# Scores in halves of 64 keys, feed-forward parts as full passes at the jump, and the first two turned features copied by ScalarE, in a decoder layer on one Trainium2 core

## Chip, cores and metric

The kernel runs on 1 core of one Trainium2 chip. The metric is the device time of one execution in microseconds, the median of several runs. Everything is computed in f32.

## What is computed

One decoder layer on x of 4 batches x 1024 rows x 256 features, with a context of 77 rows for each batch:

```python
x = x + attn(layernorm(x), wq, wk, wv, wo)                  # 16 heads of 16
x = x + xattn(layernorm(x), ctx, Wq, Wk, Wv, Wo, bo)        # 16 heads of 64, 77 keys
x = x + ffn(layernorm(x), Wr, br, W1, b1, W2, b2)           # one of 8 experts for each batch

# attn, for each head; qn and kn are the squared norms of q and k
diff_sq = maximum(qn + kn - 2 * q @ k.T, 0)
denom   = maximum((1 - qn) * (1 - kn), 1e-6)
cosh    = maximum(1 + 2 * diff_sq / denom, 1)
out     = softmax(-arccosh(cosh)) @ v
```

Since exp(-arccosh(z)) = z - sqrt(z * z - 1), the kernel never forms an exponential here. It computes z for each pair of query and key as one product of prepared features of 18 numbers a head, takes the root, and sums over the keys.

## The kernel before, in words

**The work of a batch.** A batch goes through a front (normalisation, q, k and v, features, turning the features so that they lie on partitions), the attention over 64 quads, the cross-attention over 8 tiles of 128 rows, and the feed-forward. The front of batch b + 1 runs inside the end of batch b, and the feed-forward of batch b runs beside the attention quads of batch b + 1. So batch 0's quads have no feed-forward beside them, batches 1 to 3 have, and the feed-forward of batch 3 stands alone at the end.

**A quad** (q from 0 to 63) is four heads, 512 queries and 128 keys. `scores(q)` (from L1280) makes four products on TensorE, one for each head j: the stationary operand is kT on the rows 32j to 32j + 17 with 128 columns (the keys), the moving operand is qT of the same rows with 512 columns, and the result goes to a PSUM bank of its own: banks 0 and 1, and the pair 2, 3 or 4, 5 in turn. An f32 product is two passes on the array, each with a weight load of its own. ScalarE squares bank 0 (L532; banks 0 and 1 in every fourth quad), VectorE takes bank 1 (L889, L896) and the pair (L891), GpSimd squares the pair (L416), ScalarE takes the root of all four (L540), and `weigh(q)` (L1316) adds the products of the weights and v into bank 6: four products on all 128 rows with 32 columns each. Quad q + 1's scores wait until banks 0 and 1 have been read (`squared`, `z_second`) and the pair of quad q - 1 (`z_pair`). At the start of each half of a head group L1312 opens the sum with a product of Gm, a 128 x 128 matrix for each of four head groups that comes from `front_gmat` (L1224) and VectorE (L744).

**The order of TensorE's work** is written out by hand. `batch(b)` makes Gm, calls `scores(0)` and `beside(0)`, and then takes a branch on a flag in memory (`pe.If(fast == 0)`, recorded at L1441): the general path for inputs whose norms are low, or the fast one, which is far away in the instruction stream since the general path lies between. This is the jump. In the fast path each q does `scores(q)`, then the sums of one quad (batch 0) or of two quads at every second q (batches 1 to 3), then `beside(q)`. `beside` does the parts of the feed-forward of the batch before at the places in `hidden_slots` and `Y_AT`: `hidden_slots(0)` is (0, 1, 2, 3), so four parts at quad 0, ahead of the jump. Part s is `hidden_part` (L1242): a product of 128 rows x 128 hidden features with 512 columns of xT, which `hidden_beside` always asks for in 4 groups of 32 columns. Two parts make one product of the hidden layer; of the parts 0 to 3 ScalarE reads the first product (L523) and VectorE the second (L758), and the parts of quad 1 wait for both. The waits that stand ahead of the parts of quad 0 are those for the last Gm (`g_ready`) and for the bias (`b1_out`).

**The turned features.** `front_turns` (L1209) goes through 16 turns, each four transposes of 128 x 128 into one of four PSUM banks (`turn_place`), so turn n waits for the copy of turn n - 4 out of its bank (`after_turned`). ScalarE copies the even turns (`front_turned`, L513), VectorE the odd ones (L733). VectorE's queue has `front_features` and `front_low` (L718 to L727) ahead of its first copy and the flag (L738, L739) between turns 7 and 9. ScalarE's has the copies of v (L507) ahead. Gm of a batch's third group and the scores of quad 0 wait for turns up to the last.

Of the kernel before, what the change touches and what calls it, by code (L numbers as in the profile page):

```python
# [13 lines left out]
P = 128  # L14
# [5 lines left out]
def decoder_layer(nc, x, ctx_in, wq, wk, wv, wo, Wq, Wk, Wv, Wo, bo, Wr, br, W1, b1, W2, b2, out):  # L20
# [3 lines left out]
    S = 32  # L24
# [3 lines left out]
    E, _, FF = W1.shape  # L28
    T = N // P
    CT = C // P  # L30
    G = H // 4
    GP = G // 2
    QW = 512
# [5 lines left out]
    PT = -(-NKEY // P)  # L39
# [3 lines left out]
    NF = D + 2  # L43
# [4 lines left out]
    with ctx:  # L48
# [44 lines left out]
        kT = kq[:, 0:G * N].rearrange("p (g n) -> p g n", g=G)  # L93
        qT = kq[:, G * N:2 * G * N].rearrange("p (g n) -> p g n", g=G)
# [86 lines left out]
        def x_piece(t, i):  # L181
            return PS[:, (4, 5, 7 if t else 4)[i], :]

        def x_place(t):
            return PS[:, 3 if t == T - 2 else 6, 0:C]

# [7 lines left out]
        def hidden_slots(q):  # L194
            return ((0, 1, 2, 3), (4, 5), (6,), (7,))[q] if q < 4 else (q + 3, q + 4) if q < 28 and q % 2 else ()

        def hidden_place(f):
            return PS[:, 6 if f == 1 else 7, :]
# [25 lines left out]
        def by_vector(q):  # L224
# [4 lines left out]
            x_in=16, presets=2, f_stats=1, f_std=1, f_xhat=T, f_tr=TH, f_xt=TH,  # L229
            qk=TH, v=T, squares=TH, qk_out=TH, norm=TH, shrink=TH, scales=TH, v_out=T,  # L230
            nlow=1, nlowT=1, flag=1, scaled=2,
            turned=4 * G, turn_s=2 * G, turn_v=2 * G, gmat=G, g_ready=G,
            scored=QUADS, squared=QUADS, z_second=by_vector(QUADS), z_pair=QUADS, z_sq_pair=QUADS,
            z_sq_second=by_vector(QUADS), rooted=QUADS, pv=QUADS,
            acc_out=HALVES, inverse=HALVES, shared=HALVES, o_ready=2 * GP - 1 + 4,
# [19 lines left out]
        def after(eng, name, n, b):  # L255
            assert 0 < n <= PER[name]
            eng.wait_ge(sem[name], PER[name] * b + n)
# [18 lines left out]
        def turn_place(n):  # L276
            return PS[:, (6, 7, 2, 3)[n % 4], :]

        def after_turned(eng, n, b):
            after(eng, "turn_s", (n + 1) // 2, b)  # L280
            if n >= 2:
                after(eng, "turn_v", n // 2, b)

        def pair_banks(p):
            return PS[:, 2 + 2 * (p % 2):4 + 2 * (p % 2), :]
# [156 lines left out]
        def _(act):  # L442
# [65 lines left out]
                                   ACT.Copy).then_inc(sem["v_out"], 1)  # L508

            def front_turned(b):  # L510
                for n, (w, g, half) in list(enumerate(TURNS))[0::2]:
                    after(act, "turned", n + 1, b)
                    act.activation((qT, kT)[w][:, g, half * 512:(half + 1) * 512], turn_place(n), ACT.Copy  # L513
                                   ).then_inc(sem["turn_s"], 1)
# [146 lines left out]
        def _(dve):  # L661
# [66 lines left out]
                                  norms[:, :, 1, :, :].rearrange("p t g j -> p t (g j)"), -1.0, 1.0, ALU.mult, ALU.add)  # L728

            def front_turned(b, half):  # L730
                for n, (w, g, _) in list(enumerate(TURNS))[half * 2 * G + 1:(half + 1) * 2 * G:2]:
                    after(dve, "turned", n + 1, b)
                    dve.tensor_copy((qT, kT)[w][:, g, half * 512:(half + 1) * 512], turn_place(n)  # L733
                                    ).then_inc(sem["turn_v"], 1)
# [339 lines left out]
        def _(pe):  # L1074
# [173 lines left out]
            def hidden_beside(b, s):  # L1248
                if s % 2 == 0:
                    f = s // 2  # L1250
                    if f == 0:
                        after(pe, "b1_out", 1, b)
                    elif f == 2:
                        after(pe, "h_act", 1, b)
                        after(pe, "h_dve", 1, b)
                    elif f > 2:
                        after(pe, "h_act" if f % 2 else "h_dve", (f + 1) // 2, b)
                hidden_part(b, s, hidden_place(s // 2), 4)

            def hidden_done(b):  # L1260
                after(pe, "w2_in", PER["w2_in"], b)
# [21 lines left out]
            def batch(b):  # L1283
                def scores(q):
                    g, qh, kt = q // T % G, q // (T * G), q % T
                    if q == 0:
                        after_turned(pe, 4 * G, b)
                        after(pe, "v_out", T, b)
                        after(pe, "qk_out", TH, b)
                        if b:  # L1290
                            after(pe, "b1_out", 1, b - 1)
                    if q == 1:
                        after(pe, "g_ready", 2 if b else 1, b)
                    if q >= 1:
                        after(pe, "squared", q, b)
                        if not second_by_scalar(q - 1):
                            after(pe, "z_second", by_vector(q), b)
                    if q >= 2:
                        after(pe, "z_pair", q - 1, b)
                    for j, bank in ((0, 0), (1, 1), (2, pair_bank(q)), (3, pair_bank(q) + 1)):  # L1300
                        mm = pe.matmul(PS[:, bank, :], kT[j * S:j * S + NF, g, kt * P:(kt + 1) * P],  # L1301
                                       qT[j * S:j * S + NF, g, qh * QW:(qh + 1) * QW], start=True, stop=True)
                    mm.then_inc(sem["scored"], 1)

                def weigh(q):
# [185 lines left out]
                for t in range(3, T):  # L1491
                    if t == TH:
                        after(pe, "xt", TH, b)
                    x_scores(t, range(3))
                    if t < T - 1:
                        x_turn(t - 1, range(1))
                    x_scores(t, range(3, 4))
                    if t == T - 1:
                        x_weigh(t - 2, range(4, PT))
                    x_turn(t - 1, range(3) if t == T - 1 else range(1, 3))  # L1500
                    x_weigh(t - 1, range(4) if t == T - 2 else range(PT))
                after(pe, "shifted", T, b)
                x_turn(T - 1)
                if b + 1 < B:
# [78 lines left out]
```

## Time and profile before

| | us |
|---|---|
| median of 3 runs | 1399.27 (1398.98 to 1400.58) |
| the profiled execution | 1400.48 |
| its span, first to last instruction | 1398.6 |
| TensorE busy (passes) | 1345.8, 96% |
| VectorE busy | 1029.0, 74% |
| ScalarE busy | 864.0, 62% |
| GpSimd busy | 617.8, 44% |
| mean granted TensorE clock | 0.991 of full speed |

A span is what the profiler recorded between the first and the last instruction; the execution's own time is a little longer. In the rows below PE is TensorE's passes, PEld its weight loads, DVE VectorE, ACT ScalarE, POOL GpSimd, SP the queue that issues DMAs. Times of starts are microseconds from the span's start. The quads of batch 0 start at 91.4, those of batch 1 at 389.9, of batch 2 at 717.4, of batch 3 at 1042.7. Busy time of passes that run side by side counts once in a sum, and the mean of one is longer than its share.

### The profile page before, as it was taken

To read this page: it belongs to the slowest core of one execution; us is meant where nothing else is said; L and a number is where in the kernel's file an instruction comes from. 1 tells how busy PE (TensorE), PEld (TensorE's weight loads), DVE (VectorE), ACT (ScalarE), POOL (GpSimd) and SP (SyncE) were. 2 spreads that over 40 slices of the span, in tenths; PEclk is the share of its full clock that TensorE was granted. 3 is DMA by queue.
4 is the path that set the end of the run, shared out by engine and by line. 5 is a ranking of instruction groups with operands and counts; after the bars stand their busy time and mean duration, and the time that the engine had idled before them with its cause. 6 is when DMAs were issued, how large, how long until landed. Compare 5 with 4: busy or idle time off the path is not lost.

```text
span 1398.6 us, 23927 instructions
## 1 busy us (share of the span) xinstructions
PE 1345.8 (96%) x9744; PEld 682.8 (49%) x9744; DVE 1029.0 (74%) x1576; ACT 864.0 (62%) x900; POOL 617.8 (44%) x334
## 2 busy tenths in 40 slices
PE   7999999899999999999999999999999999999979
PEld 5672222487732233377652233368772233358737
DVE  1568999778758888777867878877868788967721
ACT  4539998633458888832448888842438888853310
POOL 1118898400148778600128867810107876930010
PEclk9999999999999999999999999999999999999989
DMA  6830000000300000010030000010040000000010
GB/s 172 270 124 1 2 1 1 2 0 1 128 12 1 2 1 16 2 46 1 6 133 1 1 2 16 2 47 0 1 138 2 1 1 16 1 17 1 1 64 30
DMA packets 38554, 44.24 MB, mean 32 GB/s; under 512 B 5633, under 2 KB 35545, under 8 KB 38425
## 3 DMA queue, kind: packets, MB, share of 16 engines
q1 hardware_dynamic: 38425, 42.48, 9.3%
q8 instruction: 86, 1.41, 0.4%
q14 instruction: 43, 0.35, 0.1%
HBM read 28.18 MB, written 14.29 MB: 30 GB/s over the span
## 4 chain that ended last, share of the span: by engine, by line
PE 84%; ACT 5%; issue 5%; DVE 4%; POOL 2%; DMA 0%; ACTq 0%; SPq 0%; DVEq 0%
PE PS L1301 16%; PE PS L1316 13%; PE PS L1388 10%; PE PS L1425 10%; PE PS L1269 8%; PE PS L1242 8%; PE PS L1180 4%; PE PS L1411 2%; PE PS L1312 2%; ACT arena_t L532 2%; PE PS L1329 2%; PE PS L1224 2%; ACT arena_t L540 2%; PE PS L1209 1%; PE PS L1095 1%
## 5 line engine op out<-in xcount | busy, mean ns | idle before, releaser
L416 POOL TENSOR_TENSOR arena_t<-arena_t 128x1024 f32<-128x1024 f32 x256 | 556.3, 2177 | 306.1 <-DVE arena_t L891 303.5
L540 ACT ACTIVATE arena_t<-arena_t 128x2048 f32<-128x2048 f32 x256 | 487.9, 1909 | 1.3 <-POOL arena_t L416 0.6
L891 DVE TENSOR_SCALAR arena_t<-PS 128x1024 f32<-128x1024 f32 x256 | 311.0, 1215 | 18.7 <-PE PS L1301 18.6
L1301 PE MATMUL PS<-kq 18*128 18x512 f32 x2048 | 292.6, 640 | 22.5 <-ACT arena_t L532 12.6
L532 ACT ACTIVATE arena_t<-PS 128x512 f32<-128x512 f32 (+1 forms) x256 | 181.0, 707 | 133.7 <-PE PS L1301 129.6
L1316 PE MATMUL PS<-arena_t,v_aug 128*32 128x512 f32 x2048 | 253.5, 599 | 2.8 <-ACT arena_t L540 2.8
L889 DVE TENSOR_SCALAR arena_t<-PS 128x512 f32<-128x512 f32 x192 | 131.8, 686 | 95.6 <-PE PS L1301 94.3
L1301 PEld LDWEIGHTS PS<-kq 18*128 18x128 f32 x2048 | 80.7, 183 | 210.6 <-issue 117.5
L392 POOL MEMSET arena_a<- 128x3328 f32 (+1 forms) x8 | 14.7, 1834 | 306.1 <-PE PS L1425 253.3
L1425 PE MATMUL PS<-arena_m,arena_a 128*128 128x256 f32 (+1 forms) x640 | 144.8, 380 | 0.4
L1388 PE MATMUL PS<-arena_m,x_xT 128*128 128x308 f32 x512 | 141.4, 424 | 2.5 <-DVE arena_t L957 2.5
L599 ACT ACTIVATE arena_a<-PS 128x512 f32<-128x512 f32 (+1 forms) x96 | 46.1, 524 | 153.8 <-PE PS L1411 153.6
L1316 PEld LDWEIGHTS PS<-arena_t,v_aug 128*32 128x32 f32 x2048 | 54.2, 109 | 171.4 <-issue 122.6
L896 DVE TENSOR_TENSOR arena_t<-arena_t 128x512 f32<-128x512 f32 x192 | 134.2, 699 | 0.0
L1242 PE MATMUL PS<-x_xT,arena_w 128*32 128x512 f32 (+1 forms) x832 | 124.9, 609 | 3.9 <-DMA arena_w<-in_L_ffn_W_dram 3.9
L1425 PEld LDWEIGHTS PS<-arena_m,arena_a 128*128 128x128 f32 (+1 forms) x640 | 119.0, 190 | 17.3 <-ACT arena_a L599 1.9
L1269 PE MATMUL PS<-arena_w,arena_a 128*32 128x256 f32 (+1 forms) x1664 | 121.6, 381 | 0.0
L1388 PEld LDWEIGHTS PS<-arena_m,x_xT 128*128 128x128 f32 x512 | 95.2, 190 | 36.4 <-DVE arena_t L957 4.1
L1269 PEld LDWEIGHTS PS<-arena_w,arena_a 128*32 128x32 f32 (+1 forms) x1664 | 69.7, 116 | 66.7 <-issue 37.7
L605 ACT ACTIVATE arena_t<-arena_t 128x1232 f32<-128x1232 f32 x32 | 39.4, 1231 | 61.9 <-DVE arena_t L957 61.8
L1242 PEld LDWEIGHTS PS<-x_xT,arena_w 128*32 128x32 f32 (+1 forms) x832 | 33.4, 117 | 85.9 <-issue 77.3
L964 DVE TENSOR_REDUCE psumr<-arena_t 128x16 f32<-128x1232 f32 x32 | 45.7, 1428 | 31.4 <-ACT arena_t L605 31.4
(118 smaller groups left out, 1240.8 us busy)
## 6 DMA issues: line engine op xcount, KB each, us to landing
arena_m<-m_cols_dram SPq DMA_DIRECT2D x4, 1232.0 KB
arena_m<-n_rows_dram SPq DMA_DIRECT2D x4, 1152.0 KB
arena_w<-in_L_ffn_W_dram SPq DMA_DIRECT2D x4, 1024.0 KB, 8.9
arena_w<-in_L_ffn_W_dram SPq DMA_DIRECT2D x4, 896.0 KB, 5.1
m_cols_dram<-kq SPq DMA_DIRECT2D x4, 616.0 KB, 6.3
n_rows_dram<-kq SPq DMA_DIRECT2D x8, 308.0 KB
m_cols_dram<-arena_t SPq DMA_DIRECT2D x4, 616.0 KB, 6.6
n_rows_dram<-arena_t SPq DMA_DIRECT2D x8, 308.0 KB
```

Of the source, the lines that this page charges most:

```text
L416: pool.tensor_tensor(zt, zt, zt, ALU.mult).then_inc(sem["z_sq_pair"], 1)
L532: act.activation(root[:, q % NBUF, 0:n * QW], PS[:, 0:n, :].rearrange("p j q -> p (j q)"), ACT.Square, bias=1.0).then_inc(sem["squared"], 1)
L540: act.activation(root[:, q % NBUF, :], root[:, q % NBUF, :], ACT.Sqrt, bias=-1.0).then_inc(sem["rooted"], 1)
L889: dve.tensor_scalar(z_second, PS[:, 1, :], 0.0, 1.0, ALU.max, ALU.add).then_inc(sem["z_second"], 1)
L891: dve.tensor_scalar(root[:, q % NBUF, 2 * QW:4 * QW], PS[:, pair_bank(q):pair_bank(q) + 2, :].rearrange("p j q -> p (j q)"), 0.0, 1.0, ALU ...
L896: dve.tensor_tensor(z_second, z_second, z_second, ALU.mult).then_inc(sem["z_sq_second"], 1)
L1242: mm = pe.matmul(bank[j * n:(j + 1) * n, :], W1_sb[:, c, ft * P + j * n:ft * P + (j + 1) * n], xT[:, c, half * 512:(half + 1) * 512], star ...
L1269: last = pe.matmul(place[j * n:(j + 1) * n, :], hT[:, f, t * P + j * n:t * P + (j + 1) * n], W2_sb[:, f, :], start=(f == 0), stop=(f == FT ...
L1301: mm = pe.matmul(PS[:, bank, :], kT[j * S:j * S + NF, g, kt * P:(kt + 1) * P], qT[j * S:j * S + NF, g, qh * QW:(qh + 1) * QW], start=True, ...
L1316: mm = pe.matmul(acc[j * S:(j + 1) * S, :], v_aug[:, kt, 4 * g + j, :], root[:, q % NBUF, j * QW:(j + 1) * QW], start=False, stop=(kt == T ...
L1388: last = pe.matmul(PS[:, i, 0:4 * NK], xT[:, c, t * P:(t + 1) * P], Mb[:, c, 4 * i * NK:4 * (i + 1) * NK], start=(c == 0), stop=(c == CT - 1))
L1425: last = pe.matmul(x_place(t), pT[0:n, t % 2, k, :], Nb[0:n, k, :], start=(k == 0), stop=(k == PT - 1))
```

## The change

1. From the third quad of each batch (q > 1) each score product of 128 keys becomes two of 64 keys. The first goes to partitions 0 to 63 of its bank, the second to 64 to 127.
2. The four feed-forward parts at quad 0, ahead of the jump, are made with all 128 columns at once in place of 4 groups of 32.
3. ScalarE copies turn 1 as well as the even turns, VectorE the odd ones from 3 on. The counts of the two semaphores follow (`turn_s` 9 and `turn_v` 7 a batch in place of 8 and 8), and TensorE's waits are worked out from them.
4. The number 4 in two calls of the cross-attention gets the name AHEAD.

```diff
-            turned=4 * G, turn_s=2 * G, turn_v=2 * G, gmat=G, g_ready=G,
+            turned=4 * G, turn_s=2 * G + 1, turn_v=2 * G - 1, gmat=G, g_ready=G,
...
+        def turned_by_scalar(n):
+            return n == 1 or n % 2 == 0
+
         def after_turned(eng, n, b):
-            after(eng, "turn_s", (n + 1) // 2, b)
-            if n >= 2:
-                after(eng, "turn_v", n // 2, b)
+            by_scalar = sum(turned_by_scalar(i) for i in range(n))
+            after(eng, "turn_s", by_scalar, b)
+            if n > by_scalar:
+                after(eng, "turn_v", n - by_scalar, b)
...
             def front_turned(b):
-                for n, (w, g, half) in list(enumerate(TURNS))[0::2]:
+                for n, (w, g, half) in enumerate(TURNS):
+                    if not turned_by_scalar(n):
+                        continue
                     after(act, "turned", n + 1, b)
...
             def front_turned(b, half):
-                for n, (w, g, _) in list(enumerate(TURNS))[half * 2 * G + 1:(half + 1) * 2 * G:2]:
+                for n, (w, g, _) in list(enumerate(TURNS))[half * 2 * G:(half + 1) * 2 * G]:
+                    if turned_by_scalar(n):
+                        continue
                     after(dve, "turned", n + 1, b)
...
-                hidden_part(b, s, hidden_place(s // 2), 4)
+                hidden_part(b, s, hidden_place(s // 2), 4 if s >= len(hidden_slots(0)) else 1)
...
                     for j, bank in ((0, 0), (1, 1), (2, pair_bank(q)), (3, pair_bank(q) + 1)):
-                        mm = pe.matmul(PS[:, bank, :], kT[j * S:j * S + NF, g, kt * P:(kt + 1) * P],
-                                       qT[j * S:j * S + NF, g, qh * QW:(qh + 1) * QW], start=True, stop=True)
+                        n = P // 2 if q > 1 else P
+                        for keys in range(0, P, n):
+                            mm = pe.matmul(PS[keys:keys + n, bank, :],
+                                           kT[j * S:j * S + NF, g, kt * P + keys:kt * P + keys + n],
+                                           qT[j * S:j * S + NF, g, qh * QW:(qh + 1) * QW], start=True, stop=True,
+                                           skip_group_check=n < P)
                     mm.then_inc(sem["scored"], 1)
```

## Rows read from the trace of the kernel before

**Rows 1.** The page: totals of the engines, and the chain that ended last.

```profile
PE 1345.8 (96%) x9744; PEld 682.8 (49%) x9744; DVE 1029.0 (74%) x1576; ACT 864.0 (62%) x900; POOL 617.8 (44%) x334
...
PE 84%; ACT 5%; issue 5%; DVE 4%; POOL 2%; DMA 0%; ACTq 0%; SPq 0%; DVEq 0%
```

**Rows 2.** Windows of batches 0 and 2: us; busy PE, PEld, DVE, ACT, POOL; clock, DMA, GB/s.

```profile
110.00:200.00 90.00, 82.99 (x632) 18.62 (x624) 82.98 (x106) 87.79 (x75) 79.98 (x37) 1.00 0.01 1
...
724.00:916.00 192.00, 190.67 (x1796) 58.45 (x1796) 155.47 (x206) 163.19 (x137) 147.55 (x75) 1.00 0.01 4
```

**Rows 3.** TensorE's waits, 724 to 916 us; L532 from 110 to 200 us.

```profile
PE PS L1301 <- ACT arena_t L532: 1.3, 3, 0.7
...
L532 ACT ACTIVATE arena_t<-PS x37: 588/612/1057, 112.3 to 199.3; 128x512 f32<-128x512 f32 x28, 128x1024 f32<-128x1024 f32 x9
```

**Rows 4.** TensorE's timeline in batch 2: start, us, line, operands, count.

```profile
770.45 1.14 PE L1301 MATMUL PS<-kq 18*128 18x512 f32 x8
771.52 1.93 PE L1242 MATMUL PS<-x_xT,arena_w 128*32 128x512 f32 x16
773.37 1.14 PE L1301 MATMUL PS<-kq 18*128 18x512 f32 x8
```

**Rows 5.** Instructions of L1301 and L1242 in batch 2: ns, least/median/most.

```profile
L1301 PE MATMUL PS<-kq x352: 587/634/692, 746.2 to 877.1; 18*128 18x512 f32 x176
...
L1242 PEld LDWEIGHTS PS<-x_xT,arena_w x160: 106/110/110, 747.3 to 802.5; 128*32 128x32 f32 x160
L1242 PE MATMUL PS<-x_xT,arena_w x160: 592/592/617, 747.3 to 803.0; 128*32 128x512 f32 x160
```

**Rows 6.** TensorE's timeline around the jump of batches 2, 1 and 3.

```profile
718.44 3.64 PE L1242 MATMUL PS<-x_xT,arena_w 128*32 128x512 f32 x32
723.21 1.14 PE L1301 MATMUL PS<-kq 18*128 18x512 f32 x8 [1.13 <-issue]
...
734.49 1.14 PE L1301 MATMUL PS<-kq 18*128 18x512 f32 x8
...
390.97 3.64 PE L1242 MATMUL PS<-x_xT,arena_w 128*32 128x512 f32 x32
395.99 1.14 PE L1301 MATMUL PS<-kq 18*128 18x512 f32 x8 [1.37 <-issue]
...
409.17 1.14 PE L1301 MATMUL PS<-kq 18*128 18x512 f32 x8
...
1043.76 3.64 PE L1242 MATMUL PS<-x_xT,arena_w 128*32 128x512 f32 x32
1048.41 1.14 PE L1301 MATMUL PS<-kq 18*128 18x512 f32 x8 [1.01 <-issue]
```

**Rows 7.** Weight loads on the timeline of batch 2.

```profile
771.51 0.16 PEld L1242 LDWEIGHTS PS<-x_xT,arena_w 128*32 128x32 f32 x8 [0.76 <-issue]
```

**Rows 8.** The branch of L1441, batch 2's and all four; VectorE's last Gm.

```profile
L1441 PEldq COMPARE_BRANCH  x1: 3696/3696/3696, 719.3 to 719.3; - x1
...
L1441 PEldq COMPARE_BRANCH  x4: 3582/3772/3867, 92.5 to 1044.7; - x4
...
717.48 0.29 DVE L744 TENSOR_TENSOR Gm<-PS,neg_block 128x128 f32<-128x128 f32 x1 [1.50 <-PE PS L1224]
```

**Rows 9.** Window after the jump of batch 1; columns as in rows 2.

```profile
396.00:402.90 6.90, 6.90 (x44) 1.59 (x44) 3.29 (x5) 2.16 (x4) 2.27 (x1) 0.75 0.01 2
```

**Rows 10.** Timeline of the turns ahead of batch 2.

```profile
702.00 2.35 PE L1209 MATMUL PS<-ident,arena_a 128*128 128x128 f32 x20
...
702.63 0.60 ACT L513 ACTIVATE kq<-PS 128x512 f32<-128x512 f32 x1
...
703.51 0.60 ACT L513 ACTIVATE kq<-PS 128x512 f32<-128x512 f32 x1 [0.28 <-PE PS L1209]
...
704.01 1.28 DVE L733 COPY kq<-PS 128x512 f32<-128x512 f32 x2
...
704.84 1.50 PE L1209 MATMUL PS<-ident,arena_a 128*128 128x128 f32 x12 [0.49 <-DVE kq L733]
...
84.59 1.50 PE L1209 MATMUL PS<-ident,arena_a 128*128 128x128 f32 x12 [0.50 <-DVE kq L733]
```

More of the change, by code:

```diff
@@ L182, in x_piece @@
             return PS[:, (4, 5, 7 if t else 4)[i], :]
+        AHEAD = 4
         def x_place(t):
@@ L1498, in batch @@
                     if t == T - 1:
-                        x_weigh(t - 2, range(4, PT))
+                        x_weigh(t - 2, range(AHEAD, PT))
                     x_turn(t - 1, range(3) if t == T - 1 else range(1, 3))
-                    x_weigh(t - 1, range(4) if t == T - 2 else range(PT))
+                    x_weigh(t - 1, range(AHEAD) if t == T - 2 else range(PT))
                 after(pe, "shifted", T, b)
```

## The prediction

> **What bounds the kernel now.** I read the page's totals and chain of waits first. TensorE is busy for 96% of the span and carries 84% of the chain that ended last; 5% of that chain is "issue", time in which it waited for nothing that the profile shows [rows 1]. So a change pays where TensorE is the last to be ready, or where that issue time sits. The windows tell the batches apart. In the middle of batch 2 TensorE is busy for 190.7 of 192 us, ScalarE for 163.2. In batch 0 there is no feed-forward of an earlier batch to do beside attention, and there ScalarE is full, 87.8 of 90 us, and TensorE is not [rows 2]. TensorE's waits agree: in 192 us of batch 2 it stood three times, 1.3 us together [rows 3]. Batches 1 to 3 have the same structure, so their attention loop runs at TensorE's pace and batch 0's at ScalarE's.
>
> TensorE's timeline gives the pace: a score group of 8 passes (4 heads, two passes for each f32 product) begins at 770.45, the next group of another shape at 771.52, and the next scores at 773.37 [rows 4]. A score group thus holds the engine for 1.07 us. What is that made of? A pass of the first wave lasts 692 ns and one of the second 587 [rows 5]: the first also waits for its own weights, so a visible load of 128 columns is 105 ns. For groups of 32 columns the same difference is 617 - 592 = 25 ns [rows 5]. A wave of passes over 512 columns takes 0.429 us: 32 passes of L1242 in groups of four take 3.64 us, less one first pass (0.617) and its stagger (0.02), over seven waves [rows 6]. What is left of the 1.07, 1.07 - 0.105 - 2 x 0.429 = 0.107 us, passes before a group of another shape begins.
>
> **Part 1, scores by halves of 64 keys.** It takes out 4 products of 128 columns and puts in 8 of 64, for 62 quads of a batch: 16 passes and 16 loads in place of 8 and 8. Bytes, banks and readers stay, and the semaphore is still on the last product. First, do the halves run side by side? The trace shows row groups side by side (scores, 8 passes in 1.14 us) and column groups side by side (L1242, on all rows), not both at once [rows 4, 5]. Both halves of a row group stream the same queries; the four groups of L1242 also stream one and the same operand at full pace. I take it that they do. Then a visible load of 64 columns lies between 25 ns (32 columns) and 105 (128); in proportion 52, a gain of 53. Against it stands the start of more tiles. Eight loads of 109 ns take 0.16 us in all, so loads of successive tiles start up to (0.16 - 0.11)/7 = 7 ns apart [rows 5, 7]; the last of 8 tiles starts 7 x 7 = 49 ns after the first, that of 4 tiles 21 ns, a loss of 28. Net 25 ns a score group. TensorE is last in all but 3 of the 62 quads of batches 1 to 3 [rows 3]: 3 x 59 x 0.025 = 4.4 us. In batch 0 ScalarE covers it and I take nothing; were that cover gone, it would be 62 x 0.025 = 1.6. Bounds: 53 ns each if the later starts cost nothing (-9.4 us), and 28 ns lost each if the load is no shorter (+5.0). Queues: no engine but TensorE gets instructions here. In the jump's quads (0 and 1) the old form stays.
>
> A rule speaks against this part. The Trainium skill's page "TensorE: Matmul & The Clock Gate" (Part 3, what overlaps) says that a weight load runs beside a matmul in flight only where the row group differs, and the two halves share one. In the trace L1242's four column groups share all rows, and eight of their loads lie within 0.16 us, beside passes of 592 ns [rows 5, 7]; so here the trace speaks against the rule.
>
> **Part 2, long passes at the jump.** In batches 1 to 3 quad 0 has four feed-forward parts of 8 passes of 32 columns; they become two passes of 128 columns each, 8 passes in all for 32. TensorE's work hardly changes: eight waves of 0.429, a load of 105 for 25. What changes is when the sequencer gets through. In batch 2 the parts run from 718.44; the branch of L1441 begins at 719.3, when three waves, 12 of the 32 passes, have begun (the third at 718.44 + 0.025 + 2 x 0.429 = 719.32), and takes 3.70 us (3.58 to 3.87 over four batches) [rows 8]. The passes are out at about 722.08, the next scores begin at 723.21, after 1.13 us of issue [rows 6]. With 8 passes the sequencer need not wait for room: 20 passes were still to start when it reached the branch, and now the whole tail is 8. What then holds it back is the wait for the last Gm, ready at 717.48 + 0.29 = 717.77 [rows 8]. So the branch begins between 717.8 and 718.5 and ends between 721.5 and 722.2. The parts end, with the 0.107 for another shape, at 718.44 + 0.105 + 8 x 0.429 + 0.107 = 722.08. The branch is hidden or nearly so, and the scores of quad 1 start about 1.1 us sooner. Batch 1 by the same sum: 390.97 + 3.64 = 394.61 for 395.96 (1.35 us), for batch 3 1047.40 for 1048.38 (0.98) [rows 6]; the starts after the jump are the rows' less 0.03, since the first pass shows that much after its load. Together 3.4 us.
>
> Batch 1 has more. After its idle 1.37 us the granted clock fell: 0.75 over the next 6.9 us, that is the 1.2 GHz level for about half of them [rows 9]. From the first pass of quad 1 to that of quad 5 it takes 409.17 - 395.99 = 13.18 us, batch 2 734.49 - 723.21 = 11.28 [rows 6]: 1.9 us. Batches 2 and 3 idled for 1.13 and 1.01 us and kept the 2.4 GHz level; with the idle time gone I expect batch 1 to keep it too. Part 2 is 5.3 us; bounds 2.5 (the branch ends 0.3 late in each batch and the clock falls) and 5.6. What is late next: VectorE's copy of the second feed-forward product comes at the same place after the parts and is awaited by the parts of quad 1, which now follow more closely; I count under 0.1 a batch. Batch 0 has no parts there, and its jump stays.
>
> **Part 3, the turned features.** 16 banks of transposes go through four PSUM banks, so turn 5 needs the copy of turn 1. VectorE makes it, after five small operations, only at 704.01, as the first of two copies until 705.29; TensorE did 20 transposes from 702.00 at 0.109 each ((2.35 - 0.27)/19) and would go on at 704.18, but goes on at 704.84 [rows 10]. With the change ScalarE copies turns 0, 1, 2, 4 and so on; it has free time between 703.23 and 703.51, its copies last 0.60, so turn 1 is copied by about 703.75 and turn 2 by 704.25, ahead of turn 6 (704.18 + 0.44 = 704.62). VectorE then begins with turn 3 at 704.01, ready at 704.70, needed at 705.05. The stall of 0.66 us goes, and the next is not late. It occurs in each of the four fronts (batch 0: the same gap): 2.6 us; bounds 1.3 and 2.8. The constant AHEAD is a name for 4 and costs nothing.
>
> **The sum.** 4.4 + 5.3 + 2.6 = 12.3 us. The profiled execution took 1400.5 us around a span of 1398.6; the median of the runs is 1399.3, 1.2 below it. So 1388.2 for an execution like the profiled one, and **1387.0** for the median.
>
> **The rivals.**
> (a) The halves' weight loads go one after the other within a row group: no visible load is saved, and the time is 1391.4; with the later starts on top, 1396. For it: no row has both kinds of tile at once. Against: column groups load side by side.
> (b) The branch cannot start sooner, because the sequencer is held by something else than room, such as the score group ahead. Then part 2 gives nothing: 1392.3. Against: it reached the branch with 20 passes still to start, more than the 16 that the scores of quad 0 and the new parts hold together.
> (c) **Slower.** The two halves of a row group take turns on the array. Each score group then takes two waves more, 0.86 us: 177 x 0.86 = 152 us in batches 1 to 3. In batch 0 a quad would hold TensorE for 1.07 + 0.86 and its sums' 0.025 + 2 x 0.429 + 0.107, 2.92 us, where 36 quads now take 87.0, 2.42 each [rows 3]: 62 x 0.5 = 31 more. With the gains of parts 2 and 3 that is 1399.3 + 183 - 7.9 = 1574. The place is the score groups, and it decides from 45 ns a group (7.9/177) on. The rule quoted in part 1 would bring exactly this; against it stand the four column groups of L1242.
> (d) Later starts cost nothing, the full 53 ns: 1382.0.
> (e) The change does not do what it says in part 3: ScalarE's queue makes turn 2 late instead, and 2.6 us stay: 1389.6.
>
> **How the numbers follow.** Forecast 0.62, (a) 0.14, (b) 0.07, (c) 0.04, (d) 0.09, (e) 0.04. The range 1381.0 to 1394.0 holds the forecast with the bounds of parts 2 and 3, (a) without its worst end, (b), (d) and (e). A measurement of this kernel can tell about 0.2% (2.8 us) from no change. Faster by more: 0.93; within: 0.03 (parts of (a) and (b) together); slower: 0.04, which is (c).
>
> **What would show it.** In the changed profile: score groups of 16 passes, first wave some 50 ns longer than the second rather than 105, and 1.045 us from their start to the next group's; 2.90 for 2.93 us between scores of batches 1 to 3, with ScalarE's idle time there slightly smaller; 8 passes of 128 columns at the jump, the branch beginning before they do and no issue time before quad 1; the granted clock at its upper level through batch 1's start; no gap after 20 transposes. A score group above 1.12 us, an idle stretch still there at the jump, or a new gap at turn 6 or 7 would prove a part wrong.

## The result and the profile after

The changed kernel takes 1387.78 us (median of 4 runs, 1386.19 to 1392.22) beside 1399.12 for the kernel before. The ratio is 0.992, with a 95% interval of 0.990 to 0.994. A repeat of the comparison, among the experiments below, gave 0.9924 (0.9905 to 0.9943). That is 11.3 us less, for 12.3 foretold.

The profile's page of the kernel after, profiled in an execution of 1392.22 us: the span, the totals of the engines, the chain that ended last.

```profile
span 1390.4 us, 27743 instructions
...
PE 1336.3 (96%) x11656; PEld 667.7 (48%) x11656; DVE 1029.1 (74%) x1572; ACT 865.9 (62%) x904; POOL 619.4 (45%) x334
...
PE 80%; POOL 6%; DVE 5%; ACT 4%; issue 4%; DMA 1%; ACTq 0%; SPq 0%; POOLq 0%; DVEq 0%
```

TensorE has 9.5 us less to do and 1,912 passes more [rows 1]; it is still the bound. This execution was the longest of the four. Its TensorE timeline shows why, in a place that the change doesn't touch: the transposes at the start (L1178) were reached late.

```profile
60.15 3.65 PE L1178 MATMUL PS<-ident,arena_w 128*128 128x128 f32 x16 [5.34 <-issue]
```

The same idle time was 1.1 us in the profiled execution of before, and from 1.0 to 3.2 in the others of this study. From quad 0 of batch 0 to the end, the trace of before has 1398.6 - 91.4 = 1307.2 us and that of after 1390.4 - 95.5 = 1294.9: 12.3 less.

Where did it come from? The starts of quads 0, 1, 2, 5 and 63 cut each batch into stages. In us, before and after:

| | quad 0 to 1 | 1 to 2 | 2 to 5 | 5 to 63 | 63 to the next batch |
|---|---|---|---|---|---|
| batch 0 | 5.08, 5.50 | 4.69, 4.11 | 9.90, 8.78 | 145.94, 146.00 | 132.87, 132.39 |
| batch 1 | 6.06, 4.70 | 4.79, 2.93 | 8.43, 8.34 | 174.50, 173.18 | 133.70, 132.99 |
| batch 2 | 5.81, 4.70 | 2.95, 2.92 | 8.35, 8.35 | 174.51, 173.18 | 133.69, 132.99 |
| batch 3 | 5.70, 4.70 | 2.95, 2.92 | 8.35, 8.35 | 174.50, 173.19 | (end) 164.44, 164.70 |

The fourth column is the halves: 1.33 us a batch over 58 quads, 23 ns each. The first is the jump: 3.5 us over three batches. The last is the turned features: 0.7 us for each of the fronts of batches 2 and 3, and 0.48 for that of batch 1, where something else in the changed kernel's trace took 0.2 longer (its transposes themselves are 0.7 shorter there too). The first front stands ahead of quad 0 of batch 0, outside the table. The second column of batch 1 (1.86 us) is what the prediction ascribed to the clock, and it is the part that needed the experiments. Batch 0's first three columns hold 1.3 us less that no part foretold: quads 0 to 5 take 19.67 and 18.39. They vary as much between executions of one kernel, 17.89 and 19.62 in two more of the kernel before.

**The halves in the trace.** TensorE's timeline in batch 2, one line of its weight loads, L1314's passes and loads from 740 to 780 us (ns, least/median/most), and the window and TensorE's waits over quads 2 to 63.

```profile
733.29 1.11 PE L1314 MATMUL PS<-kq 18*64 18x512 f32 x16
734.34 1.92 PE L1331 MATMUL PS<-arena_t,v_aug 128*32 128x512 f32 x16
736.19 1.11 PE L1314 MATMUL PS<-kq 18*64 18x512 f32 x16
```

```profile
733.29 0.23 PEld L1314 LDWEIGHTS PS<-kq 18*64 18x64 f32 x16 [0.84 <-issue]
```

```profile
L1314 PE MATMUL PS<-kq x216: 587/588/638, 739.6 to 779.0; 18*64 18x512 f32 x108
L1314 PEld LDWEIGHTS PS<-kq x208: 127/130/131, 742.0 to 778.6; 18*64 18x64 f32 x104
```

```profile
724.00:912.00 188.00, 186.46 (x2276) 53.43 (x2276) 153.02 (x202) 162.47 (x135) 146.29 (x75) 1.00 0.02 5
```

```profile
PE PS L1314 <- ACT arena_t L541: 1.5, 3, 0.7
```

Sixteen passes take 1.11 us where eight took 1.14 [rows 4]. All eight tiles of a wave run at once, the two halves on the same rows among them. A pass of the first wave lasts 638 ns, one of the second 587: a visible load of 51 ns for 105 [rows 5]. The next group begins 1.05 us after this one, for 1.07. TensorE still waits three times in this stretch, 1.5 us [rows 3]: the gain was not handed to another engine.

**The jump.** TensorE's timeline in batch 2, the branch there and in all four batches, and VectorE's last Gm before it.

```profile
714.42 1.14 PE L1314 MATMUL PS<-kq 18*128 18x512 f32 x8
715.49 3.70 PE L1253 MATMUL PS<-x_xT,arena_w 128*128 128x512 f32 x8
719.12 1.14 PE L1314 MATMUL PS<-kq 18*128 18x512 f32 x8
720.20 1.92 PE L1253 MATMUL PS<-x_xT,arena_w 128*32 128x512 f32 x16
722.05 1.11 PE L1314 MATMUL PS<-kq 18*64 18x512 f32 x16
```

```profile
L1456 PEldq COMPARE_BRANCH  x1: 3357/3357/3357, 714.9 to 714.9; - x1
...
L1456 PEldq COMPARE_BRANCH  x4: 3357/3720/4269, 96.6 to 1037.0; - x4
```

```profile
714.53 0.29 DVE L755 TENSOR_TENSOR Gm<-PS,neg_block 128x128 f32<-128x128 f32 x1 [1.50 <-PE PS L1235]
```

The last Gm is ready at 714.82 and the branch begins 0.07 later, 0.47 us after quad 0's first pass and ahead of the parts; before it began 1.98 after. So it ends at 718.25, the parts end at 719.12, and the line of quad 1's scores has no idle time [rows 6]. In batches 1 and 3 the branch takes 3.69 and 3.75 us, under the 4.2 that there are, and quads 0 to 1 take 4.70 again.

**The turned features.** The timelines of TensorE, ScalarE and VectorE ahead of batch 2.

```profile
699.74 3.66 PE L1220 MATMUL PS<-ident,arena_a 128*128 128x128 f32 x32
```

```profile
700.38 1.58 ACT L522 ACTIVATE kq<-PS 128x512 f32<-128x512 f32 x3
```

```profile
701.76 1.49 DVE L744 COPY kq<-PS 128x512 f32<-128x512 f32 x2
```

ScalarE's first three copies stand in a row, VectorE's first is turn 3, and the transposes run as 32 without the gap after 20 [rows 10].

### The profile page after: what moved, and what is told of

The parts are those of the page before. It is cut to its first block, busy times and chain, and to the rows that moved or that the text cites. A ratio compares the mean times of both kernels' runs of the same rounds, so it can differ in the third digit from the quotient of the medians.

```text
span 1390.4 us, 27743 instructions
## 1 busy us (share of the span) xinstructions
PE 1336.3 (96%) x11656; PEld 667.7 (48%) x11656; DVE 1029.1 (74%) x1572; ACT 865.9 (62%) x904; POOL 619.4 (45%) x334
## 4 chain that ended last, share of the span: by engine, by line
PE 80%; POOL 6%; DVE 5%; ACT 4%; issue 4%; DMA 1%; ACTq 0%; SPq 0%; POOLq 0%; DVEq 0%
PE PS L1314 14%; PE PS L1331 11%; PE PS L1440 10%; PE PS L1403 9%; PE PS L1253 8%; PE PS L1280 8%; POOL arena_t L423 4%; PE PS L1191 4%; PE PS L1426 2%; PE PS L1235 2%; ACT arena_t L541 2%; PE PS L1327 2%; PE PS L1220 2%; PE PS L1200 2%; POOL arena_w L415 2%
## 5 line engine op out<-in xcount | busy, mean ns | idle before, releaser
L1314 PE MATMUL PS<-kq 18*64 18x512 f32 (+1 forms) x4032 | 286.1, 614 | 21.4 <-ACT arena_t L541 17.0
L1314 PEld LDWEIGHTS PS<-kq 18*64 18x64 f32 (+1 forms) x4032 | 61.2, 131 | 208.1 <-issue 112.3
L907 DVE TENSOR_TENSOR arena_t<-arena_t 128x512 f32<-128x512 f32 x192 | 137.0, 713 | 0.0
```

Of the source, the lines that this page charges most:

```text
L907: dve.tensor_tensor(z_second, z_second, z_second, ALU.mult).then_inc(sem["z_sq_second"], 1)
L1314: mm = pe.matmul(PS[keys:keys + n, bank, :], kT[j * S:j * S + NF, g, kt * P + keys:kt * P + keys + n], qT[j * S:j * S + NF, g, qh * QW:(qh ...
```

## The experiments

"The kernel before" is run again beside each. None of these kernels leaves out or changes any of the computation.

**The parts one by one.** Each of the three edits alone on the kernel before.

> Part 1 alone: score products of 64 keys from quad 2 on, with the old jump and the old copies. Theory (a shorter visible load, less later starts, in 59 quads of each of batches 1 to 3): score groups of 1.045 us to the next shape for 1.07, quads 2.90 us apart for 2.93, 4.3 us less than the kernel before (some 1395). Rival (halves help nothing by themselves, the gain of the whole change lies in the jump and the turns): within 1 us of the kernel before. The idle time ahead of quad 1 stays at 1.0 to 1.4 us in batches 1 to 3, and the gap after 20 transposes stays. Open: whether the clock of batch 1 falls after the jump in this execution too.

> Part 2 alone: the four parts at quad 0 as 8 passes of 128 columns. Theory (the branch is reached as soon as the last Gm is ready and is hidden behind the passes): no issue time ahead of quad 1 of batches 1 to 3, 3.4 us less, and 1.9 more where the clock of batch 1 had fallen; 5.3 in all (some 1394). Rival (the clock falls in batch 1 for another reason than the idle time): 3.4 us less and the dip still there. In batch 0 nothing changes.

> Part 3 alone: ScalarE copies turns 0, 1, 2, 4 and so on. Theory: the gap of 0.66 us after 20 transposes goes in each of four fronts, 2.6 us less (some 1396.6). Rival (work after the turns, the bias or the flag, is late anyway): under 1 us less, with a new gap ahead of the Gm products.

| alone | us (before 1399.32) | ratio | in its trace |
|---|---|---|---|
| halves | 1394.16 | 0.9962 (0.9945 to 0.9979) | quads 5 to 63 take 173.18 |
| long parts at the jump | 1395.33 | 0.9971 (0.9959 to 0.9982) | quads 0 to 1 take 4.70; branch at 0.47 |
| turned features | 1396.16 | 0.9975 (0.9964 to 0.9986) | each front 0.68 shorter |

Each trace shows its own part's stage changed by the amount in the table above. By the times alone they bring 5.2, 4.0 and 3.2, 12.3 together, and their intervals are nearly as wide as themselves. The long parts alone were expected to bring 5.3; 4.0 is within what its interval allows (2.5 to 5.7). The trace resolves what the time can't: the halves' stage gives 4.0 us.

One thing didn't fit. The halves alone keep the old jump, with 1.07 us of idle time in batch 1, and yet its quads 1 to 2 took 2.95:

```profile
396.80 1.14 PE L1303 MATMUL PS<-kq 18*128 18x512 f32 x8 [1.07 <-issue]
397.87 1.93 PE L1242 MATMUL PS<-x_xT,arena_w 128*32 128x512 f32 x16
399.72 1.31 PE L1303 MATMUL PS<-kq 18*64 18x512 f32 x16
```

The turned features alone keep it too, and took 3.75, with the clock at its upper level. So the 4.79 of the kernel before was not simply what an idle stretch costs.

**The change once more.**

> The changed kernel once more, beside its parts on one chip. If the parts are independent its gain is their sum (12.3 us, some 1387). It also looks at the stall of 5.3 us ahead of the first transposes of batch 0's front (at 55 to 60 us), which the profiled execution of the changed kernel had and the one of before had with 1.1 us: theory (it is in no part of the change, and differs from execution to execution): another length here, and all lengths among the part kernels; rival (it belongs to the changed kernel): 5 us here again and 1 us in the kernels with the old code.

1388.88 us, ratio 0.9924 (0.9905 to 0.9943), profiled at a span of 1385.0. Batches 1 to 3 repeat to 0.02 us up to quad 63. The idle time ahead of the first transposes is 2.0 us here for 5.3: it differs between executions of one kernel and doesn't belong to the change.

**Quarters of 32 keys.** Does the law of load and tile starts carry further?

```diff
-                        n = P // 2 if q > 1 else P
+                        n = P // 4 if q > 1 else P
```

> The changed kernel with score products of 32 keys in place of 64 from quad 2 on (16 tiles, 32 passes a group). Theory (visible load falls with the columns, each further tile starts 7 ns later): load 0.025, the last of 16 tiles 0.105 after the first: a group of 1.07 us again, quads of batches 1 to 3 2.93 us apart, the 4 us of the halves gone (some 1392). Rival (later starts cost nothing and only the load counts): groups of 0.99 us, 2.85 between quads, 9 us less than with halves' 2.90 in all from the kernel of before's pace. Rival 2 (one tile more or less is without effect): as the changed kernel.

1400.88 us, ratio 1.001 (1.000 to 1.002), where some 1392 was expected: the whole gain of the change is gone. TensorE's timeline, L1314's passes from 740 to 800 us, and TensorE's timeline in batch 3.

```profile
768.59 1.15 PE L1314 MATMUL PS<-kq 18*32 18x512 f32 x32
769.67 1.93 PE L1253 MATMUL PS<-x_xT,arena_w 128*32 128x512 f32 x16
...
L1314 PE MATMUL PS<-kq x640: 587/598/612, 741.3 to 799.4; 18*32 18x512 f32 x160
...
1048.71 1.91 PE L1253 MATMUL PS<-x_xT,arena_w 128*32 128x512 f32 x11 [0.81 <-issue]
```

The visible load falls again, to 612 - 587 = 25 ns, but a group takes 1.08 us: the last of 16 tiles starts 0.116 us after the first, by the starts of single instructions. Sixteen starts cost more than the shorter load saves. Quads 5 to 63 take 175.61, 42 ns a quad more than with halves, and in batch 0, where ScalarE had covered TensorE's changes, 147.90 for 146.00. Another 1.9 us lies in batch 3's quads 1 to 2, 4.78 us for 2.92: a stall as in batch 1 of before, in another batch. These three make 11 of the 13 us by which this form is slower than the changed kernel; the rest isn't traced.

**The parts at the jump in 2 groups of 64.** How short must the tail be?

```diff
-                hidden_part(b, s, hidden_place(s // 2), 4 if s >= len(hidden_slots(0)) else 1)
+                hidden_part(b, s, hidden_place(s // 2), 4 if s >= len(hidden_slots(0)) else 2)
```

> The changed kernel with the four parts at quad 0 in 2 groups of 64 columns: 16 passes and 16 loads in place of 8 and 8, on the array for the same time. Theory (the sequencer has room ahead of the array for 8 passes with their loads and some more, not for 16 that cannot start before the array changes shape): the branch begins when the parts begin, 1.09 us after the scores of quad 0, as in batch 0, where 16 Gm passes stand ahead of it, and not at 0.47 as in the changed kernel; it then ends 4.5 to 5.1 us after them, and up to 0.4 us of issue comes back a batch. Rival (only the wait for the last Gm holds the branch): 0.47 again and no issue time.

1391.6 us, ratio 0.994 (0.9922 to 0.9958). TensorE's timeline at batch 3's jump:

```profile
1034.71 3.65 PE L1253 MATMUL PS<-x_xT,arena_w 128*64 128x512 f32 x16
1038.69 1.14 PE L1314 MATMUL PS<-kq 18*128 18x512 f32 x8 [0.32 <-issue]
1039.76 2.88 PE L1253 MATMUL PS<-x_xT,arena_w 128*32 128x512 f32 x16
```

The branch begins 1.09 us after quad 0's first pass, that is when the parts do, and its length decides: after 3.31, 3.58 and 3.78 us quads 0 to 1 take 4.66, 4.81 and 5.02. With 16 passes and their 16 loads between the scores and the branch the sequencer stands until the array has turned to the new shape; with 8 and 8 it passes before. That the change of shape is what it waits for is read from the time of 1.09 us, and not shown by a run of its own. Here too quads 1 to 2 of batch 3 are long, 3.91 us.

**Long passes for every part.**

```diff
-                hidden_part(b, s, hidden_place(s // 2), 4 if s >= len(hidden_slots(0)) else 1)
+                hidden_part(b, s, hidden_place(s // 2), 1)
```

> The changed kernel with all 32 feed-forward parts of a batch as passes of 128 columns, not only the four at the jump. Theory (outside the jump the form of a part changes only its visible load, 0.105 for 0.025 us): 15 groups a batch in three batches, 0.08 each, 3.6 us more than the changed kernel (some 1391.5); quads with parts 2.98 us apart, those with sums 2.90. Rival (fewer instructions are a gain everywhere): faster than the changed kernel.

1391.38 us, ratio 0.9935 (0.9917 to 0.9952). Quads 5 to 63 take 173.90, 0.72 more for 12 groups: 60 ns each, not 80. The visible load of 105 takes the place of 25, but in the old form the last of four tiles also started 0.02 us after the first.

**Gm's passes behind batch 0's jump.** Batch 0 has 16 Gm passes where the others have parts.

```diff
-                    if b == 0 and q < G - 1:
-                        front_gmat(b, range(q + 1, q + 2))
+                    if b == 0 and 1 <= q < G:
+                        front_gmat(b, range(q, q + 1))
...
-                        front_gmat(b, range(2, G))
+                        front_gmat(b, range(1, G))
```

> The changed kernel with batch 0's 16 Gm passes of quad 0 taken from ahead of the jump to quad 1 (and those of quads 1 and 2 to 2 and 3). If the sequencer reaches the branch as soon as few instructions stand ahead of it, the branch of batch 0 begins at about the start of quad 0's scores instead of 1.09 us after, and quad 1 starts about 1.1 us sooner; quad 3 then has 2.8 us of TensorE's work in place of 2.3, so 0.5 to 1 us less in all, too little to time. Rival (the branch's length grows where it starts sooner, since something else brings the code at its own time): quad 1 starts no sooner.

1389.62 us, ratio 0.9914 (0.9892 to 0.9937): not told apart from the change. TensorE's timeline, and a window behind the gap (columns as in rows 2):

```profile
94.17 1.14 PE L1314 MATMUL PS<-kq 18*128 18x512 f32 x8
98.09 2.09 PE L1314 MATMUL PS<-kq 18*128 18x512 f32 x8 [2.78 <-issue]
100.11 3.78 PE L1235 MATMUL PS<-v_aug,arena_a 128*128 128x128 f32 x16
...
98.10:104.00 5.90, 5.90 (x32) 4.17 (x40) 2.49 (x4) 0.60 (x1) 3.31 (x2) 0.52 0.01 3
```

The branch now begins 0.87 us ahead of quad 0's scores and quads 0 to 1 take 3.89 for 5.50, but TensorE has nothing to do for 2.8 us, the granted clock behind it is 0.52, its 1.2 GHz level, and the passes take nearly twice as long. Quads 0 to 5 take 18.60 for 18.39.

**Halves in quads 0 and 1 too.**

```diff
-                        n = P // 2 if q > 1 else P
+                        n = P // 2
```

> The changed kernel with halves in quads 0 and 1 too, the only quads left in the old form. If what counts at the jump is only how much stands between the last Gm wait and the branch, 8 more passes in the scores of quad 0 do not move the branch (0.47 us after their start), and quad 0 to quad 1 takes 4.67 us for 4.70, quad 1 to 2 2.90 for 2.93: 0.2 us less in all, too little to time. Rival (16 passes and loads of the scores fill the sequencer's room, and the first code after the jump comes too slowly for 32 instructions): the branch begins later than 0.47 or idle time shows in quad 1, up to 1 us a batch.

1387.08 us, ratio 0.9921 (0.989 to 0.9951), no different from the change. Eight more passes and loads of quad 0 don't delay the branch (0.47 again), and each of these quads is 0.02 to 0.03 us shorter. So the old form in the first two quads protects nothing that shows here.

**The kernel before, looked at twice more,** with no edit, for the stall of batch 1.

> The kernel before, unchanged, for a second profiled execution. The fall of the clock after the jump of batch 1 cost 1.9 us in the first one, and neither kernel with the old jump (halves alone, turns alone) showed it. If it comes with the idle time ahead of quad 1 (1.37 us in the first), it shows where that is longest and not otherwise.

> The kernel before, unchanged, for a third profiled execution: the same question, and the length of the stall ahead of the first transposes of batch 0 (1.1 us in the first), expected to differ between executions of one kernel.

First the profiled execution of before, then the two others: TensorE's timeline behind quad 1's scores of batch 1, the last weight loads of the first and of the second, and two windows of the first (columns as in rows 2).

```profile
397.06 3.76 PE L1242 MATMUL PS<-x_xT,arena_w 128*32 128x512 f32 x16
...
397.00:400.80 3.80, 3.80 (x24) 0.79 (x20) 2.42 (x3) 0.60 (x1) 1.72 (x1) 0.57 0.00 0
397.50:400.70 3.20, 3.20 (x16) 0.58 (x8) 2.10 (x3) 0.28 (x1) 1.61 (x1) 0.50 0.00 0
...
398.90 0.18 PEld L1242 LDWEIGHTS PS<-x_xT,arena_w 128*32 128x32 f32 x2 [0.34 <-issue]
```

```profile
396.69 1.91 PE L1242 MATMUL PS<-x_xT,arena_w 128*32 128x512 f32 x13
398.81 1.05 PE L1242 MATMUL PS<-x_xT,arena_w 128*32 128x512 f32 x3 [0.21 <-issue]
...
398.82 0.14 PEld L1242 LDWEIGHTS PS<-x_xT,arena_w 128*32 128x32 f32 x2 [1.12 <-issue]
```

```profile
397.93 1.91 PE L1242 MATMUL PS<-x_xT,arena_w 128*32 128x512 f32 x13
400.18 1.05 PE L1242 MATMUL PS<-x_xT,arena_w 128*32 128x512 f32 x3 [0.33 <-issue]
```

The clock stays at its upper level in the two others (1.00), after idle times of 1.02 and 1.30 us, and still quads 1 to 2 take 4.20 and 4.32 for 2.95. After 13 of 16 passes TensorE gets no more instructions for a while. In the second execution the branch ended at 395.5 and the next instruction comes 3.3 us later. So there are two things in batch 1 of the kernel before: a second stall, 1.25 to 1.37 us long where it stands alone, and a fall of the clock, which came in one execution of five with the old jump.

In the first execution the two overlap. Its clock is down from 397.5, and the late load comes only at 398.90, so the second stall did not set the fall off; the idle time of 1.37 us at the jump was ahead of it. Sixteen such passes wholly at the lower level take 3.58 us with all their instructions there (batch 2 of the last experiment below), 1.73 more than the usual 1.85. Here the first 0.44 us was at the upper level, so I estimate that the fallen clock alone would have cost some 1.3 us, about as much as the late load alone. Together they cost 1.86, and so either of them without the other would have left most of it.

What is the second stall? In the compiled program I counted TensorE's instructions from the start of its stream, labels left out; no view of the profile shows these counts. The first late one has the same place modulo 256, namely 194, in all six cases: batch 1 of before (three executions) and of the turned features alone, batch 3 of the quarters and of the groups of 64. If the code behind a jump arrives in blocks of 256 instructions, the second block comes some 3.1 to 3.5 us after the branch's end. It is late only if the border between the two blocks lies close behind the landing, the place where TensorE goes on after the jump. Counted from quad 1's first score, the border is 44 instructions away in batch 1 of before, 72 and 100 in batches 2 and 3, and 128, 238 and 92 in the changed kernel. The long parts alone have it at 92 in batch 1, so that run took away the idle time and the stall of the block together and can't tell them apart. The halves alone have it at 76 in batch 1, and there a trace of it shows at full clock: quad 2's scores take 1.31 us for 1.11, and quads 2 to 5 8.47 for 8.34.

**The code moved, and nothing else.** This is the test. TensorE's instructions that are never executed go into the general path of the changed kernel, so that the border lies 44, 8 and 100 instructions behind quad 1's first score in batches 1, 2 and 3.

```diff
                     features_again()
+                    for _ in range((0, 84, 146, 18)[b]):
+                        pe.drain()
```

> The changed kernel with 84, 146 and 18 drain instructions put into TensorE's general path of batches 1, 2 and 3, which is never taken: they are not executed, and only move the code of the fast path. In four profiled executions in which TensorE stalled inside quad 1 after the jump (the kernel before twice or more in batch 1, the turns alone in batch 1, the form with 64 columns in batch 3, the quarters in batch 3) the first instruction that came late stands at one and the same place modulo 256 in the compiled code of TensorE. Theory (code comes in blocks of 256 instructions, the next one some 3.4 us after the branch is done): in batch 1 the border now lies 44 instructions after the first of quad 1's scores, and quad 1 takes 0.6 to 1.2 us longer than 2.92; in batch 2 it lies 8 instructions after it, so the scores themselves are held until 3.4 us after the branch, 7 to 7.6 us after quad 0's start, and quads 0 to 2 take some 2.5 us longer in all; in batch 3 it lies 100 after it and nothing changes. Some 1391.5 in all, more where a clock falls. Rival (the stall comes with the length of the idle time or with the clock, not with the place of the code): quad 0 to 2 as in the changed kernel in all three batches, 4.70 and 2.92.

1393.21 us, ratio 0.9965 (0.9947 to 0.9983) against the kernel before, for 0.992 of the change. Batch 2: TensorE's timeline, its weight loads, and a window of the stretch behind the gap.

```profile
715.54 1.13 PE L1314 MATMUL PS<-kq 18*128 18x512 f32 x4
718.52 2.08 PE L1314 MATMUL PS<-kq 18*128 18x512 f32 x4 [1.85 <-issue]
720.52 3.64 PE L1253 MATMUL PS<-x_xT,arena_w 128*32 128x512 f32 x16
724.10 1.42 PE L1314 MATMUL PS<-kq 18*64 18x512 f32 x16
```

```profile
715.54 0.30 PEld L1314 LDWEIGHTS PS<-kq 18*128 18x128 f32 x4 [0.76 <-issue]
718.52 0.50 PEld L1314 LDWEIGHTS PS<-kq 18*128 18x128 f32 x4 [2.68 <-issue]
```

```profile
718.50:724.10 5.60, 5.58 (x21) 1.10 (x21) 2.42 (x3) 0.60 (x1) 1.56 (x1) 0.50 0.01 3
```

The scores of quad 1 stop after 4 loads and 4 passes, 8 instructions, exactly at the border. They go on at 718.52, 3.4 us after the branch ended at 715.09, and the clock is at its lower level behind the gap, 0.50. From quad 1 to quad 2 it takes 8.56 us for 2.92.

Batch 1, TensorE's timeline and its last late load:

```profile
392.99 1.14 PE L1314 MATMUL PS<-kq 18*128 18x512 f32 x8
394.06 2.33 PE L1253 MATMUL PS<-x_xT,arena_w 128*32 128x512 f32 x16
396.32 1.11 PE L1314 MATMUL PS<-kq 18*64 18x512 f32 x16
...
395.34 0.14 PEld L1253 LDWEIGHTS PS<-x_xT,arena_w 128*32 128x32 f32 x2 [0.27 <-issue]
```

Here the border costs 3.33 - 2.93 = 0.4 us, less than the 1.25 to 1.37 in the kernel before. The branch is out earlier, at 392.27, 0.7 us ahead of quad 1's scores for 0.2, and 395.34 is only 3.1 us later. Batch 3 is as in the changed kernel, 1044.71 for the parts and 1046.56 for quad 2. In batch 1 0.6 to 1.2 us was expected and in batch 2 some 2.5; the fallen clock, which the expectation left out, makes up for much of the rest. The two stalls are 6.0 us together, and the ratios differ by 0.0045, 6.3 us. The block theory stands, and its rival, that the stall belongs to the parts of batch 1 or to what they wait for, falls: only the place of the code was changed.

The Trainium skill's page "Runtime: NRT & Kernel Launch" (Instruction fetch mechanics) says that instructions come in blocks of 16 KiB, 256 instructions, and that a taken branch out of the current window must fetch its target first. The rows agree: a branch of 3.3 to 4.6 us and a stall at the next border of 256. So does the queue of instructions on the profile's page of the changed kernel (packets, MB, share), 16 KB a packet:

```profile
q8 instruction: 101, 1.65, 0.5%
```

## Why the prediction held, and where it didn't

**Part 1, the halves.** Foretold 25 ns a group from 53 (a shorter visible load) less 28 (later starts); measured 23 ns a quad, and the visible load 51 by the prediction's 52. 4.0 us for 4.4. Batch 0 gave nothing, as said: 146.00 for 145.94. That all eight tiles run at once was the assumption; 16 passes in 1.11 us show it, and rivals (a) and (c) are gone. The rule of the Trainium skill's page "TensorE: Matmul & The Clock Gate" (Part 3) that the prediction quotes does not hold for these tiles: the halves' loads, on the same rows, lie within 0.23 us and beside each other's passes. Rival (d) is out too: with 53 ns a group the stage would have shrunk by 3.1 us a batch, not 1.33. The quarters bound this: the start of a further tile costs 7 to 8 ns, the load gives back less each time, and 64 keys are the best of the three sizes.

**Part 2, the idle time at the jump.** Foretold 3.4 us, measured 3.5 in this pair of traces, and 2.8 to 3.5 over the five executions with the old jump, whose branch took from 3.3 to 3.9 us. The steps hold: with fewer passes in front the branch begins earlier, 0.07 us after the last Gm, for which it was to wait, and it is hidden. Rival (b) is gone: the score group ahead holds nothing up. Its picture of the room is too simple: 16 passes with their loads behind a change of shape hold the branch until the parts begin, though in the kernel before 20 passes were still to start when it was reached. Whether passes or loads fill the room, these runs don't tell apart.

**Part 2, batch 1: the step that failed.** The prediction took the 1.9 us between quads 1 and 5 for a fall of the clock that came from the idle time ahead of it. The size came out in this pair of traces, 1.95 us, but by luck. The fall is real in this execution. It is not what the kernel before pays as a rule: with the clock at its upper level in two more executions, quads 1 to 2 were still 1.25 to 1.37 us too long, since the second block of code came late. The prediction gave that stall no term. The row of 3.76 us for 16 passes had hidden it: at a fallen clock late instructions and slow ones look alike, and I read only the windowed clock.

Nor does taking the idle time away cure the stall by itself. In the halves alone the idle time stays and all but 0.1 us of the stall is gone, with the border at 76. In the run with the moved code the idle time stays away and stalls of 0.4 and 5.6 us come, with the border at 44 and 8. The change was spared because its edits happened to move the border from 44 to 128 instructions behind quad 1's first score. What set off the fall of the clock stays open: it followed 1.37 us of idle time, and 1.30 us in another execution left the clock up. And part 2's bounds were sized for the wrong question: with the border 8 instructions away one batch lost 5.6 us.

**Part 3, the turned features.** Foretold 0.66 for each front, 2.6; measured 0.68 with this part alone, 2.7 over four fronts. ScalarE was early enough, and rival (e) is gone. The prediction's 703.75 for the copy of turn 1 doesn't follow from its 703.23 and 0.60, which give 703.83; nothing hung on it.

**The sum.** 12.3 foretold, 12.3 from quad 0 to the end in this pair of traces and 11.3 in the medians, within the interval of 8.4 to 14.1. That the trace gives 12.3 again is luck. From quad 0 on the foretold terms came to 11.3: 4.0 for the halves, 3.5 for the jump, 1.9 for batch 1 and 1.9 for three fronts. The first front's 0.7 lies ahead of quad 0. The other 1.0 is batch 0's first quads, 1.3 less, and the end of batch 3, 0.3 more. Batch 0's quads 0 to 5 differ by 1.7 us between the two profiled executions of the changed kernel, and its first quad begins at 95.5 in one and at 89.9 in the other. With 1.3 for batch 1, as in the executions whose clock stayed up, the terms are 4.0 + 3.5 + 1.3 + 2.7 = 11.5 us, beside the 11.3 of the medians.

## What to carry to other kernels

The jump in this unrolled program had two prices, the branch and, 3.1 to 3.5 us after its end, the next block of code. Look at how many instructions of work lie between the landing and the border, and put few and long passes ahead of a jump so that its branch is issued early.

Where waves of small tiles share the array, the visible load of the first tile and the start of the last one pull in opposite directions. Read both from the trace, the difference between first-wave and second-wave passes and the starts within a group, before a split is made finer.

When an edit seems to cure a stall in a place that it doesn't touch, move the code alone before believing the reason.

## What was unexpected

- The place of the code alone is worth 6 us (1393.21 against 1387 to 1389), half as much as the three edits.
- A branch that is the first to be reached is not free: TensorE stood 2.8 us, its clock fell, and the 1.6 us won were lost again.
- An idle time of 1.30 us left the clock at 2.4 GHz in one execution of the kernel before, and one of 1.37 us was followed by its fall in another. The wait ahead of the first transposes, in no way touched, went from 1.0 to 5.3 us.
